# Vision tower on one core: gate logits multiplied inside the norms, spare rows cleared in the embedding, streams over a constant tile on TensorE

**Profile.** How to read it: one execution, slowest core, us unless ns; L and a number is a source line. 1 busy time by engine, 2 the same in 40 slices (tenths; PEclk the granted TensorE clock), 3 DMA queues, 4 the chain that set the end, 5 groups by cost and what they waited for, 6 DMA issues and landing times. The chain is left out here.

```text
span 2583.0 us, 44974 instructions
## 1 busy us (share of the span) xinstructions
PE 2012.0 (78%) x13380; PEld 1481.1 (57%) x13380; DVE 1254.4 (49%) x2868; ACT 889.2 (34%) x1905; POOL 845.3 (33%) x825
## 2 busy tenths in 40 slices
PE   9757778878966876875996377776399837999997
PEld 9512225666745764654883122225399726999987
DVE  4479982344642115653115799995422264222222
ACT  1378762232333323432224545553122112212221
POOL 0235530012113541012551267761134302443443
PEclk9759988877957996986997699997699957999999
DMA  7000000000006750005760000000487525777764
GB/s 218 22 4 0 0 0 0 0 0 7 0 19 181 198 144 16 0 1 159 205 164 23 0 1 0 0 0 0 140 228 221 126 59 172 225 227 223 227 196 123
DMA packets 96079, 228.08 MB, mean 88 GB/s; under 512 B 22529, under 2 KB 60996, under 8 KB 87652
## 3 DMA queue, kind: packets, MB, share of 16 engines
q1 hardware_dynamic: 64708, 188.24, 22.7%
q0 software_dynamic: 31296, 38.97, 8.9%
HBM read 199.21 MB, written 28.98 MB: 88 GB/s over the span
## 5 line engine op out<-in xcount | busy, mean ns | idle before, releaser
L1849 POOL DMA_INDIRECT sums<-yblock,put x161 | 256.7, 1594 | 496.8 <-DVE yblock L2112 281.5
L1922 PE MATMUL banks<-wt,hid 128*128 128x192 f32 x1932 | 337.4, 330 | 0.0
L1922 PEld LDWEIGHTS banks<-wt,hid 128*128 128x128 f32 x1932 | 318.0, 193 | 0.2
L2102 DVE TENSOR_TENSOR hid<-sa,banks 128x512 f32<-128x512 f32 (+1 forms) x183 | 105.9, 579 | 339.8 <-ACT sa L1989 336.4
L1897 PE MATMUL banks<-xTblock,wt 128*128 128x256 f32 (+1 forms) x1464 | 267.2, 340 | 1.7 <-ACT xTblock L1968 1.2
L1844 POOL DMA_INDIRECT xblock<-table,take x169 | 168.4, 996 | 283.1 <-DVE put L2078 111.4
L1989 ACT ACTIVATE sa<-banks 128x512 f32<-128x512 f32 (+1 forms) x183 | 93.2, 509 | 480.4 <-PE banks L1908 475.4
L1897 PEld LDWEIGHTS banks<-xTblock,wt 128*128 128x128 f32 x1464 | 236.3, 193 | 23.5 <-issue 1.6
L617 PE MATMUL banks<-g,consts 128*128 128x400 f32 x384 | 184.8, 572 | 60.2 <-DVE g L756 56.2
L725 POOL TENSOR_TENSOR w<-u,spreadB 128x400 f32<-128x400 f32 x192 | 192.8, 1035 | 87.3 <-ACT spreadB L696 87.3
L2112 DVE TENSOR_SCALAR yblock<-banks,gate 128x192 f32<-128x192 f32 x161 | 61.7, 415 | 298.9 <-PE banks L1922 298.9
(11 more groups left out here) (389 smaller groups left out, 3459.7 us busy)
## 6 DMA issues: line engine op xcount, KB each, us to landing
wt<-L3f_packed SPq DMA_DIRECT2D x41, 1152.0 KB, 5.8
wt<-L_packed SPq DMA_DIRECT2D x60, 576.0 KB, 4.2
wt<-L3f_packed SPq DMA_DIRECT2D x41, 576.0 KB, 5.9
wt<-L3m_packed SPq DMA_DIRECT2D x20, 1152.0 KB, 5.8
wt<-L_packed SPq DMA_DIRECT2D x20, 579.0 KB, 4.2
wt<-L3m_packed SPq DMA_DIRECT2D x20, 577.0 KB, 5.1
pixels<-pixels SPq DMA_DIRECT2D x16, 375.0 KB, 4.2
sums<-h SPq DMA_DIRECT2D x4, 1200.0 KB
```

The costliest lines, as they stand in the source:

```text
L1849: nc.gpsimd.indirect_dma_start(t.sums, bass.IndirectOffsetOnAxis(put[:, q:q + 1], 0), y[:, b % 2, q - column_of_block[b], :], None, comput ...
L1922: last = nc.tensor.matmul(bankY[s], hid[:, m, 128 * s:128 * (s + 1)], wt[:, v, DOWN_AT + DIM * m:DOWN_AT + DIM * (m + 1)], start=(m == 0 a ...
L2102: nc.vector.tensor_tensor(hid[:, 2 * p:2 * p + 2, 0:n], sa[:, (PAIRS * v + p) % 2, 0:2 * n].rearrange("p (m n) -> p m n", m=2), second[:, ...
```

**Old kernel.**

- median of three runs: 2587.3 us (2586.78 to 2590.12)
- profiled execution: 2584.85 us, span 2583.0 us
- mean granted TensorE clock: 0.858
- TensorE matmul busy: 2012.0 us (78%)
- TensorE weight load busy: 1481.1 us (57%)
- VectorE busy: 1254.4 us (49%)
- ScalarE busy: 889.2 us (34%)
- GpSimd busy: 845.3 us (33%)

**Computes.**

```python
logits = layernorm(x) @ gate_w.T            # 8 or 16 experts, contraction over 192
probs = softmax(logits)
w, idx = top_k(probs, 2)                    # 4 in layer 3's feed-forward part
y = sum_k w[k] * expert[idx[k]](x)          # GELU, ReLU, or gated SiLU experts
h = h + y
```

**Modification.** The class gets a constant bfloat16 tile of ones, and a helper that multiplies it by itself into a PSUM bank that nobody reads, so many times. Calls of the helper stand in nine functions. The logits of four gates are multiplied inside the norm ahead of them, two tiles behind the transposes, into a bank that the routing block reads. The spare rows are cleared inside the embedding's block. Layer 1's transposed shares and its second bias are padded from 8 rows to 128. In the attention GpSimd stages the first tile ahead of its memsets, and TensorE waits for those later.

```diff
@@ class Tower @@
+        self.still = sb("still", [128, 512], dtype=BF16)
...
+    def beat(self, out, times):
+
+        for _ in range(times):
+            self.nc.tensor.matmul(out, self.still[:, 0:128], self.still[:, 0:out.shape[1]], start=True, stop=True)
@@ def embed @@
+                sp.wait_ge(zeros_done, 1)
+                sp.dma_start(t.sums[TOKENS:TOKENS + SPARE].rearrange("(s p) d -> p s d", p=128), zeros[:]).then_inc(zeroed, 16)
                 sp.wait_ge(t.loaded, 16 * CONST_PARTS)
+                sp.wait_ge(zeroed, 16)
...
+            @block.gpsimd
+            def _(pool):
+                nc.gpsimd.memset(t.still[:], 1.0).then_inc(still_done, 1)
+                nc.gpsimd.memset(zeros[:], 0.0).then_inc(zeros_done, 1)
...
+                pe.wait_ge(still_done, 1)
+                t.beat(t.bank[0], 16)
@@ def normalise, TensorE @@
+                part = 128 if wide else HALF
+                def turn_(n, u):
+                    pe.wait_ge(scaled, n + 1)
+                    pe.wait_ge(copied, n + 1)
+                    for k in range(2):
+                        last = nc.tensor.transpose(t.bank[u][0:part, TILE * k:TILE * (k + 1)],
+                                                   xs[:, u, part * k:part * (k + 1)], ident[0:TILE, 0:TILE])
+                    last.then_inc(turned, 1)
+                    t.beat(t.bank[7][:, 0:256], 1)
+                def score(n):
+                    pe.wait_ge(copied, DEPTH + n + 1)
+                    count = gate[0].shape[1]
+                    for k in range(2):
+                        nc.tensor.matmul(t.bank[LOGITS][0:TILE, count * n:count * (n + 1)],
+                                         t.xT[0:rows if k == 0 else HALF, k, TILE * n:TILE * (n + 1)], gate[k],
+                                         start=(k == 0), stop=(k == 1))
                 pe.sem_inc(turned, DEPTH)
-                with pe.Fori(0, TILES // DEPTH) as i:
-                    for u in range(DEPTH):
-                        pe.wait_ge(scaled, DEPTH * i + u + 1)
-                        pe.wait_ge(copied, DEPTH * i + u + 1)
-                        for k in range(2):
-                            part = 128 if wide else HALF
-                            last = nc.tensor.transpose(t.bank[u][0:part, TILE * k:TILE * (k + 1)],
-                                                       xs[:, u, part * k:part * (k + 1)], ident[0:TILE, 0:TILE])
-                        last.then_inc(turned, 1)
-
+                t.beat(t.bank[7], 6)
+                if gate is None:
+                    with pe.Fori(0, TILES // DEPTH) as i:
+                        for u in range(DEPTH):
+                            turn_(DEPTH * i + u, u)
+                else:
+                    for n in range(TILES):
+                        turn_(n, n % DEPTH)
+                        if n >= 2:
+                            score(n - 2)
+                    score(TILES - 2)
+                    score(TILES - 1)
+LOGITS = 4
@@ def add_back @@
+                t.beat(t.bank[7], 4)
                 with pe.Fori(0, TILES // 2) as i:
                     for v in range(2):
+                        if weights is None:
+                            t.beat(t.bank[7], 1)
@@ def layer0_mixer: ups, means @@
+                        t.beat(t.bank[7], 3)
...
+                        pe.wait_ge(bc_done, CHUNKS)
+                        t.beat(t.bank[0], 5)
@@ def route @@
+    in_place = lhs is None
+    found = t.bank[LOGITS if in_place else 0][0:TILE, 0:TILES * experts]
...
-                for i in range(TILES):
+                for i in range(0 if in_place else TILES):
                     for k in range(len(gate)):
-                        last = nc.tensor.matmul(t.bank[0][0:TILE, experts * i:experts * (i + 1)], lhs(i, k), gate[k],
+                        last = nc.tensor.matmul(found[:, experts * i:experts * (i + 1)], lhs(i, k), gate[k],
                                                 start=(k == 0), stop=(k == len(gate) - 1))
-                last.then_inc(multiplied, 1)
+                    if i == TILES - 1:
+                        last.then_inc(multiplied, 1)
+                t.beat(t.bank[7], 10)
+
+            @block.gpsimd
+            def _(pool):
+                if clear is not None:
+                    nc.gpsimd.memset(clear[:], 0.0)
...
-                dve.wait_ge(multiplied, 1)
-                one(nc.vector.tensor_copy(flat(logits[:]), t.bank[0][0:TILE, 0:TILES * experts]))
+                if not in_place:
+                    dve.wait_ge(multiplied, 1)
+                one(nc.vector.tensor_copy(flat(logits[:]), found))
@@ def layer1_mixer, before the wait for exp @@
+                    t.beat(t.bank[6], 4)
@@ def heads_attention, TensorE (GpSimd now runs stage(0, 0) ahead of its memsets) @@
-                pe.wait_ge(cleared, 1)
+                t.beat(bankO, 6)
                 pe.wait_ge(staged, 1)
                 project_qk(0)
                 project_v(0)
+                t.beat(bankO, 4)
                 pe.wait_ge(q_done, 1)
                 pe.wait_ge(v_done, 1)
                 turn_qk(0)
+                t.beat(bankO, 3)
                 pe.wait_ge(qkT_done, 1)
                 score()
                 pe.wait_ge(staged, 2)
                 project_qk(1)
                 project_v(1)
+                t.beat(bankO, 3)
                 pe.wait_ge(max_done, 1)
                 turn_(0, 0, bankR, 0, shift_turned)
+                t.beat(bankO, 3)
+                pe.wait_ge(cleared, 1)
@@ def experts, TensorE: ahead of the first block, behind the last @@
+                t.beat(t.bank[0], 10)
...
+                if out is None:
+                    t.beat(t.bank[0], 40)
@@ def layer1_ffn (layers 2 and 3 alike, without the clear) @@
-    normalise(t, t.x, 1e-5, keep=t.x, gain=w["L1_ln2_g"], bias=w["L1_ln2_b"])
+    normalise(t, t.x, 1e-5, keep=t.x, gain=w["L1_ln2_g"], bias=w["L1_ln2_b"], gate=gates(t, w["L1_gate"], HALF + 1), rows=HALF + 1)
-        shareT = t.sbuf("shareT", [8, 1, TOKENS], st)
+        shareT = t.sbuf("shareT", [128, 1, TOKENS], st)
...
-        route(t, xT_tile(t, HALF + 1), gates(t, w["L1_gate"], HALF + 1), 8, 2, masks=picked, weights=share)
-        turn(t, share, shareT[:, 0, :])
+        route(t, None, None, 8, 2, masks=picked, weights=share, clear=shareT)
+        turn(t, share, shareT[0:8, 0, :])
@@ def layer3_mixer @@
+                            if not live(n):
+                                t.beat(t.bank[7], 20)
@@ def tower @@
         embed(t)
-        zero_spare(t)
@@ def packed @@
-    a["c_L1_b2"] = f["L1_ffn_b2"].reshape(8, 1, DIM)
+    a["c_L1_b2"] = np.zeros((128, 1, DIM), np.float32)
+    a["c_L1_b2"][0:8, 0] = f["L1_ffn_b2"]
```

More of the change, by code:

```diff
@@ L149, in embed @@
         bias_done, ones_done, rows_done = t.sem("bias_done"), t.sem("ones_done"), t.sem("rows_done")
+        zeros = t.sbuf("zeros", [128, SUBS, DIM], st)
+        zeros_done, zeroed = t.sem("zeros_done"), t.sem("zeroed")
         step, var_done, root_done, h_done = t.sem("step"), t.sem("var_done"), t.sem("root_done"), t.sem("h_done")
+        still_done = t.sem("still_done")
         raw, fixed = t.bank[4:4 + DEPTH], t.bank[2:4]
@@ L278, in _, with normalise @@
                     last.then_inc(multiplied, 1)
-def normalise(t, src, eps, *, keep=None, centred=True, again=None, gain=None, bias=None, wide=False):
+                pe.wait_ge(still_done, 1)
+                t.beat(t.bank[0], 16)
+def normalise(t, src, eps, *, keep=None, centred=True, again=None, gain=None, bias=None, wide=False, gate=None, rows=HALF):
     nc = t.nc
@@ L1068, in layer0_mixer, with route @@
         add_back(t, y, t.h, widths=[128, REST], ones_row=True)
-def route(t, lhs, gate, experts, picks, masks=None, weights=None, total=None, probs=None):
+def route(t, lhs, gate, experts, picks, masks=None, weights=None, total=None, probs=None, clear=None):
+    in_place = lhs is None
+    found = t.bank[LOGITS if in_place else 0][0:TILE, 0:TILES * experts]
     nc = t.nc
@@ L1404, in _ @@
             def _(pool):
-                nc.gpsimd.memset(wide[:], 0.0)
-                nc.gpsimd.memset(v_[:], 0.0)
-                nc.gpsimd.memset(ones[:], 1.0).then_inc(cleared, 1)
                 def stage(n, v):
@@ L1416, in _ @@
                 stage(0, 0)
+                nc.gpsimd.memset(wide[:], 0.0)
+                nc.gpsimd.memset(v_[:], 0.0)
+                nc.gpsimd.memset(ones[:], 1.0).then_inc(cleared, 1)
                 stage(1, 1)
@@ L1713, in rounds @@
     return engine.Fori(0, times) if times > 1 else nullcontext(0)
[L1716 to L1731, removed]
 def experts(t, name, src, dst, masks, share, count, func, gated, norm=None, own_gain=False, out=None):
@@ L2122, in gates @@
     return [w[0:rows, 0, :], w[0:HALF, 1, :]]
-def xT_tile(t, rows):
-    return lambda i, k: t.xT[0:rows if k == 0 else HALF, k, TILE * i:TILE * (i + 1)]
 def layer1_ffn(t):
@@ L2158, in layer2_ffn @@
     size = [TILE, TILES, E]
```

(12 more changed lines are left out.)

**Estimate beforehand.** It took a serial chain across engines around the four gated norms, and elsewhere TensorE's lower clock, to bound the kernel. Savings of 28 + 4 + 28 = 60 us gave 2527 us, 8 times in 10 between 2490 and 2564.

**Effect.** Change in run time: -2.4%.

The changed kernel takes 2525.71 us (median of four runs, 2525.55 to 2531.12) against 2587.64 us before, a ratio of 0.9764 (95% interval 0.9747 to 0.9781). The profiled execution's span is 2523.9 us against 2583.0 us. The mean granted clock rose from 0.858 to 0.909. With two levels, 0.50 and 1.00, the time at the lower one is, as an estimate, twice the missing share times the span: 2 x 0.142 x 2583.0 = 734 us before, 2 x 0.091 x 2523.9 = 459 us after.

The account below looks back on a forecast made before the run.

Parts of the forecast that it names:

- The gate logits: Four gated norms with routing: logits multiplied inside the norm cut about 22 us to 13 to 15, 28 us in all.
- Nothing is won by moving the logits at half clock.: Gated norms: at half clock a tile takes 0.65 us in the norm and 0.67 us of logits, so moving gains nothing.
- The clearing of the spare rows: Before the first norm: VectorE idles 4.3 us against 0.3 us at a later one, so 4 us saved.
- The streams, 28 us.: Starts of norms, mixer, attentions, expert blocks: lift a fifth of some 730 us at lower clock; 33 less 5 us.
- The streams behind the experts hide.: Behind an expert stage: 40 streamed matmuls should hide, since VectorE waits 11.8 us for the sums there.
- The way to a slower kernel: Streams run at the lower level without lifting it, some 25 us on the path: 2600 us; chance of slower 0.04.

**Why the prediction held in its time and missed in its parts.**

**Main cause.** The kernel went from 2587.6 to 2525.7 us mostly because the streams over the constant tile (matmuls whose result nobody reads) hold TensorE's clock: without them, all else of the change in place, it took 2564.0 us at a mean clock of 0.861 instead of 0.909. So some 38 us are theirs and some 23 us the rebuilt stages', each known to some 8 us either way. That a busy TensorE alone does not lift the clock, and that the rows in use count, was shown with the same streams on one of 128 rows: 2658.8 us at 0.844, slower than before the change.

**The gate logits, said to give 28 us, 7 in each of four stages.** The four stages of norm and routing gave 3.6, 8.4, 9.2 and 1.6 us in the two traces, 22.8 us, streams and move together. With the streams kept and the logits put back into the routing blocks the kernel took 2540.25 us, so the move alone is worth 14.5 us there. The term was mis-sized because the clock was not held everywhere. Norm and logits were to shrink from 22 us to 13 to 15. Layer 2's took 13.9 us and layer 3's first 13.9 us, where the clock was mostly up; layer 1's took 21.6 us at 0.53 and layer 3's last 21.9 us at 0.50. Even the 9.2 us are not steady: in another kernel with the same code in that stage, it took 20.2 us at 0.65 instead of 13.9 us at 0.87.

**"Nothing is won by moving the logits at half clock."** This step failed. With all the streams left out, at 0.50 to 0.53, the four stages still gave 6.4, 3.5, 4.0 and 4.7 us, 18.6 us in all. With the 4 us of the clearing that is the 23 us which everything but the streams gave. The prediction took the norm's 0.65 us a tile for TensorE's own time. It was the pace of ScalarE's copies and of the chain across engines; the two transposes hold TensorE for 0.34 us. The logits' 0.57 us partly fill what was idle, and a tile takes 0.91 us instead of 1.32. At half clock the streams in this loop are a cost: 0.22 us a tile, and layer 1's and layer 3's last gated stage took 2.8 and 3.1 us more with streams than without.

**The clearing of the spare rows, 4 us.** Right: VectorE's wait before the first norm fell from 4.3 to 0.3 us.

**The streams, 28 us.** Right in kind and mis-sized twice. They were to lift 146 us out of the lower level; against the kernel without them they lift, by the mean clocks, 713 - 459 = 254 us. The gain for each lifted microsecond was smaller, 38/254 = 0.15 against 28/146 = 0.19. The prediction placed them at the starts of stages, the mixer's among them. The largest gain came inside the loop of layer 1's mixer, where four streams fill the wait for the exponentials in each pass. Its clock went from 0.83 to 1.00 and its time from 83.3 to 69.9 us, and with no streams in it (nor in layer 2's attention) it took 80.6 us. By the traces with and without streams, 7.5 us more came in the first attention, 6.6 us in layer 0's feed-forward part, and 4.9 and 5.2 us in two gated stages. TensorE: Matmul & The Clock Gate of the Trainium skill (Why this matters for your kernels) advises against idle gaps between bursts of matmuls, since they cost the clock. The mixer's trace agrees in direction: its gaps were waits of about 1.0 us, and filling them took its clock from 0.83 to 1.00.

**The streams behind the experts hide.** Right: VectorE's wait for the sums behind layer 1's experts was 10.9 us after against 11.8 us before.

**The way to a slower kernel** was streams that don't lift the clock, priced at 2600 us. The changed kernel did not go that way, but streams that don't lift the clock do cost, and more than was priced: with one row in use it was 2658.8 us.

**The total.** It came within 2 us of the forecast by luck: the misses, 28 for 38 us in the streams and 32 for 23 us in the rest, cancel.

**What to carry to other kernels.**

Where a loop waits a microsecond on another engine in each pass and its clock is between the levels, a few dense matmuls in that wait can be worth more than shorter work: here 13.4 us of 83.3 in one stage. The same matmuls on one of 128 rows won nothing (84.2 us there), so they should fill the array; row counts between were not tried. They should sit in a wait: in a loop that TensorE paces, at half clock, they cost their own length, 0.22 us for 256 columns here. Before moving work into another stage, take from the timeline how long the engine itself is held per tile, not the pace of the stage.

**What the runs showed of the hardware.**

- A busy TensorE is not enough for the clock. At 85% busy with one-row streams the mean clock was 0.844; at 78% with none, 0.861; at 82% with full streams, 0.909. TensorE: Matmul & The Clock Gate of the Trainium skill (What's actually happening) says that the clock follows how busy the engine has been. The run with one-row streams differs from that, with the busiest TensorE and the lowest clock, and the measurement decides.
- The clock fell from 1.00 to 0.50 during 64 gate matmuls of 8 columns with nearly no gap between them: 9.8 us for them, TensorE busy throughout, behind transposes that had run mostly at full clock.
- VectorE's operation on 24 elements a partition, a median of 0.177 us elsewhere in the second attention, took 6.47 us beside a GpSimd addition of 6.64 us that had begun 0.21 us earlier, and ended with it. SBUF — State Buffer of the Trainium skill (SBUF: two separate sides) says that these two engines share a pair of ports, and that for some VectorE operations whichever instruction comes first holds it for its whole length. The trace agrees.
- The same attention code took 150.4 and 155.5 us in two kernels, with the clock of its first 50 us at 0.86 and 0.73. A gated stage took 13.9 and 20.2 us in two kernels with the same code there, at 0.87 and 0.65. What moved the rise of the clock stays open.
